# New order tables, PSUM banks and end lists for an attention and routing kernel that runs four engines in software-pipelined steps

### What is the reference?

```python
x = layernorm(x + attn(x))       # 16 heads of 8; q, k rms-normed; tanh softcap 50; causal softmax; w_o
x = layernorm(x + ffn(x))
# ffn: router weight per token; the top 64 set a threshold; the 63 above it are gathered,
# rms-normed, attended among themselves (rope, mask), passed through w1, gelu, w2,
# scaled by their router weight and put back; the other tokens keep x
```

### What does the change do?

Only tables change: the half step and the place in it of the side operations on TensorE, VectorE and GpSimd, the banks and their readers, and the lists for the end. GpSimd's end list and ScalarE's tables stay. No instruction is added or left out. The layer norm at the end of a pair's work (late.ln) goes from the third iteration after it to the end of the second. The end lists and most bank entries are left out here.

```diff
 PE_ORDER = (
-    ["fin.y0T/1@-1"], ["att.S0@-2", "prep.qk0/1@0", "att.S1@-2", "pv.4/1@-1"],
-    ["pv.5/1@-1", "route.thr/1@-2"], ["pv.6/1@-1", "pv.7/1@-1"],
-    ["prep.qk1/1@0", "att.P0@-2"], ["prep.v/1@0"],
-    ["fin.y1T/1@-1"], ["att.P1@-2", "fin.yT/1@-1", "att.PV@-2"],
-    [], ["fin.wo/1@-1"],
-    ["pv.0/0@0", "pv.1/0@0", "pv.2/0@0"], ["pv.3/0@0", "att.oT@-2"],
-    ["att.wo@-2", "route.wrow/0@-1"], ["att.h2T@-2"],
-    [], ["prep.xT/0@1", "att.w1@-2"],
-    ["route.won/0@-1", "prep.qk0/0@1", "prep.qk1/0@1"], ["fin.y0T/0@0", "pv.4/0@0", "route.wrow/1@-1"],
-    ["pv.5/0@0", "pv.6/0@0"], ["route.thr/0@-1", "pv.7/0@0", "route.won/1@-1"],
-    ["prep.v/0@1"], ["fin.y1T/0@0", "late.w2@-2"],
-    ["sel.gather@-1"], ["sel.gather1@-1"],
-    [], ["fin.yT/0@0", "late.sc0@-2", "late.sc1@-2", "fin.wo/0@0", "pv.0/1@0"],
-    [], ["pv.1/1@0", "sel.ET@-1", "pv.2/1@0", "pv.3/1@0", "sel.hnT@-1"],
-    ["sel.qkv@-1"], ["sel.R@-1", "sel.R1@-1", "sel.R2@-1", "sel.R3@-1", "sel.qkT@-1"],
-    ["sel.RT@-1"], ["prep.xT/1@1", "sel.msel@-1"],
+    ["att.S0@-2"], ["att.S1@-2", "route.thr/1@-2"],
+    ["pv.4/1@-1", "pv.5/1@-1"], ["pv.6/1@-1", "pv.7/1@-1", "prep.qk0/1@0", "prep.qk1/1@0"],
+    ["prep.v/1@0"], ["fin.y1T/1@-1", "att.P0@-2"],
+    [], ["att.P1@-2", "fin.yT/1@-1"],
+    ["att.PV@-2"], ["route.wrow/0@-1", "fin.wo/1@-1"],
+    ["pv.0/0@0", "att.oT@-2", "prep.xT/0@1", "pv.1/0@0"], ["att.wo@-2", "pv.2/0@0", "pv.3/0@0"],
+    [], ["att.h2T@-2"],
+    ["att.w1@-2"], ["prep.qk0/0@1", "route.won/0@-1"],
+    ["fin.y0T/0@0", "route.wrow/1@-1"], ["route.thr/0@-1", "prep.qk1/0@1"],
+    ["pv.4/0@0", "pv.5/0@0"], ["pv.6/0@0", "pv.7/0@0", "route.won/1@-1"],
+    ["fin.y1T/0@0", "prep.v/0@1"], ["sel.gather@-1"],
+    ["late.w2@-2", "fin.yT/0@0"], ["sel.gather1@-1"],
+    ["fin.wo/0@0"], ["late.sc0@-2", "sel.R@-1", "late.sc1@-2"],
+    ["pv.0/1@0", "pv.1/1@0", "pv.2/1@0", "sel.ET@-1", "pv.3/1@0", "sel.R1@-1"], ["sel.hnT@-1", "sel.R2@-1"],
+    ["sel.qkv@-1", "sel.R3@-1"], ["prep.xT/1@1", "sel.qkT@-1", "fin.y0T/1@0"],
+    ["sel.RT@-1"], ["sel.msel@-1"],
 )
 
 VE_ORDER = (
-    ["sel.msel@-2", "fin.y0/1@-1", "att.sc0@-2"], ["att.mx0@-2", "att.sc1@-2", "att.mx1@-2"],
-    ["prep.qk0/1@0", "fin.x1/0@-1", "route.coef/1@-2", "att.den@-2", "prep.qk1/1@0"], ["fin.yU1/1@-1"],
-    ["att.PT0@-2", "prep.v/1@0", "prep.ss/1@0", "fin.y1/1@-1"], ["att.PT1@-2", "prep.root1/1@0"],
-    ["prep.root2/1@0", "prep.qkn/1@0", "fin.yT/1@-1", "late.ln@-3", "prep.hi/1@0"], ["route.w/0@-1"],
-    ["att.o@-2", "fin.res/1@-1", "att.oT@-2", "fin.ln/1@-1"], ["route.row/0@-1", "att.x1f@-2"],
-    ["att.ss@-2", "fin.root1/1@-1", "att.root1@-2", "att.root2@-2", "att.hn@-2"],
-    ["fin.root2/1@-1", "route.win/0@-1", "att.h2T@-2"],
-    ["late.root1@-3", "fin.x1/1@-1", "prep.xT/0@1"], ["att.h@-2", "route.w/1@-1", "fin.yU0/0@0"],
-    ["route.rank/0@-1", "prep.qk0/0@1", "prep.qk1/0@1", "fin.y0/0@0"], ["att.hp@-2"],
-    ["route.row/1@-1", "route.win/1@-1", "route.coef/0@-1"], ["att.g@-2"],
-    ["fin.yU1/0@0"], [],
-    ["route.rank/1@-1", "late.root2@-3", "prep.v/0@1"], ["fin.y1/0@0", "late.norm@-3", "late.proc@-2"],
-    ["prep.ss/0@1", "prep.root1/0@1", "sel.xs@-1"], ["prep.root2/0@1", "prep.qkn/0@1", "fin.yT/0@0", "sel.ss@-1"],
-    ["late.z0@-2", "sel.root1@-1", "sel.root2@-1", "sel.hn@-1"], ["prep.hi/0@1", "late.z1@-2"],
-    ["fin.res/0@0"], ["sel.ET@-1", "sel.hnT@-1"],
-    [], ["sel.qkv@-1", "fin.ln/0@0"],
-    ["fin.root1/0@0", "fin.root2/0@0", "sel.R@-1", "sel.qkT@-1", "fin.yU0/1@0"], ["sel.RT@-1", "prep.xT/1@1"],
+    ["sel.msel@-2", "att.sc0@-2", "att.mx0@-2", "att.sc1@-2"],
+    ["fin.x1/0@-1", "att.mx1@-2", "route.coef/1@-2", "fin.yU1/1@-1", "prep.qk0/1@0", "att.den@-2"],
+    ["prep.qk1/1@0", "prep.v/1@0", "fin.y1/1@-1", "att.PT0@-2", "route.w/0@-1"], ["att.PT1@-2"],
+    ["prep.ss/1@0", "fin.yT/1@-1"], ["prep.root1/1@0", "prep.root2/1@0", "prep.qkn/1@0", "att.o@-2"],
+    ["prep.hi/1@0"], ["route.row/0@-1", "fin.res/1@-1", "att.oT@-2", "prep.xT/0@1", "att.x1f@-2", "fin.ln/1@-1"],
+    ["att.ss@-2", "att.root1@-2", "fin.root1/1@-1", "att.root2@-2"],
+    ["fin.root2/1@-1", "att.hn@-2", "route.win/0@-1"],
+    ["att.h2T@-2", "late.root1@-3", "fin.x1/1@-1"], ["fin.yU0/0@0", "att.h@-2", "route.w/1@-1"],
+    ["prep.qk0/0@1"], ["route.rank/0@-1"],
+    ["att.hp@-2"], ["fin.y0/0@0", "route.row/1@-1"],
+    ["route.coef/0@-1", "route.win/1@-1", "late.root2@-3", "prep.qk1/0@1"],
+    ["fin.yU1/0@0", "route.rank/1@-1", "att.g@-2"],
+    [], ["fin.y1/0@0", "prep.v/0@1"],
+    ["late.norm@-3"], ["late.proc@-2", "prep.ss/0@1", "fin.yT/0@0"],
+    ["prep.root1/0@1"], ["sel.xs@-1", "prep.root2/0@1", "fin.res/0@0", "sel.ss@-1", "late.z0@-2", "fin.ln/0@0"],
+    [], ["sel.root1@-1", "sel.root2@-1"],
+    ["late.z1@-2", "prep.qkn/0@1", "sel.hn@-1"],
+    ["prep.hi/0@1", "sel.ET@-1", "sel.hnT@-1", "fin.yU0/1@0", "sel.qkv@-1", "sel.R@-1"],
+    ["prep.xT/1@1"], ["fin.root1/0@0"],
+    ["fin.root2/0@0", "sel.qkT@-1", "fin.y0/1@0"], ["sel.RT@-1", "late.ln@-2"],
 )
 
 POOL_ORDER = (
     ["sel.zb@-2", "route.xw/0@-1"], [],
-    ["prep.sq/1@0"], [],
-    [], [],
-    [], [],
-    [], ["prep.lo/1@0"],
-    [], [],
-    ["route.xw/1@-1"], [],
-    [], [],
-    ["att.hh@-2", "prep.sq/0@1", "att.hu@-2"], [],
-    [], [],
+    [], ["prep.sq/1@0"],
+    [], [],
+    [], [],
+    ["prep.lo/1@0"], [],
+    [], [],
+    [], ["route.xw/1@-1", "att.hh@-2"],
+    [], [],
+    [], ["att.hu@-2"],
+    [], ["prep.sq/0@1"],
     [], [],
     [], [],
     [], ["prep.lo/0@1"],
...
 BANK = {
     "att.P0": "a",
-    "att.P1": "a",
-    "att.PV": "a",
+    "att.P1": "m",
+    "att.PV": "m",
     "att.S0": "m",
-    "att.S1": "m",
+    "att.S1": "a",
     "att.h2T": "a",
-    "att.oT": "m",
-    "att.w1": "a",
-    "att.wo": "a",
-    "fin.wo/0": "a",
+    "att.oT": "a",
+    "att.w1": "m",
...
```

More of the change, by code:

```diff
@@ L213 @@
 PE_LAST = (
[L214 to L218, removed]
@@ L219 @@
-    "sel.RT@-1", "sel.msel@-1", "att.S0@-1", "att.S1@-1", "att.P0@-1", "att.P1@-1", "att.PV@-1", "att.oT@-1",
-    "att.wo@-1", "att.h2T@-1", "att.w1@-1", "late.w2@-1", "late.sc0@-1", "late.sc1@-1",
+    "att.S0@-2", "att.S1@-2", "route.thr/1@-2", "pv.4/1@-1", "pv.5/1@-1", "pv.6/1@-1", "att.P0@-2", "att.P1@-2",
+    "pv.7/1@-1", "route.wrow/0@-1", "fin.y1T/1@-1", "att.PV@-2", "fin.yT/1@-1", "att.oT@-2", "att.wo@-2",
+    "fin.wo/1@-1", "route.won/0@-1", "att.h2T@-2", "att.w1@-2", "route.thr/0@-1", "route.wrow/1@-1",
@@ L221 @@
+    "sel.gather@-1", "late.w2@-2", "route.won/1@-1", "late.sc0@-2", "sel.gather1@-1", "sel.ET@-1", "late.sc1@-2",
+    "sel.R@-1", "sel.hnT@-1", "sel.R1@-1", "sel.qkv@-1", "sel.R2@-1", "sel.R3@-1", "sel.qkT@-1", "sel.RT@-1",
+    "sel.msel@-1", "att.S0@-1", "att.S1@-1", "att.P0@-1", "att.P1@-1", "att.PV@-1", "att.oT@-1", "att.wo@-1",
+    "att.h2T@-1", "att.w1@-1", "late.w2@-1", "route.thr/1@-1", "late.sc0@-1", "late.sc1@-1",
 )
 VE_LAST = (
-    "late.ln@-3", "sel.msel@-2", "late.root1@-3", "late.root2@-3", "fin.y0/1@-1", "att.sc0@-2", "att.mx0@-2",
@@ L225 @@
[L225 to L234, removed]
@@ L235 @@
-    "att.hp@-1", "att.g@-1", "late.proc@-1", "route.coef/1@-1", "late.z0@-1", "late.z1@-1", "late.ln@-1",
-    "late.root1@-1", "late.root2@-1", "late.norm@-1",
+    "sel.msel@-2", "att.sc0@-2", "att.mx0@-2", "route.coef/1@-2", "att.sc1@-2", "att.mx1@-2", "fin.x1/0@-1",
+    "att.den@-2", "route.w/0@-1", "att.PT0@-2", "fin.yU1/1@-1", "late.root1@-3", "att.PT1@-2", "route.row/0@-1",
+    "fin.y1/1@-1", "late.root2@-3", "route.win/0@-1", "att.o@-2", "fin.yT/1@-1", "att.oT@-2", "late.norm@-3",
+    "att.x1f@-2", "att.ss@-2", "att.root1@-2", "fin.res/1@-1", "att.root2@-2", "route.rank/0@-1", "att.hn@-2",
@@ new lines @@
+    "fin.ln/1@-1", "fin.root1/1@-1", "att.h2T@-2", "fin.root2/1@-1", "fin.x1/1@-1", "att.h@-2", "route.w/1@-1",
+    "att.hp@-2", "route.row/1@-1", "att.g@-2", "route.win/1@-1", "late.proc@-2", "route.rank/1@-1", "late.z0@-2",
+    "sel.xs@-1", "sel.ss@-1", "sel.root1@-1", "sel.root2@-1", "sel.hn@-1", "sel.ET@-1", "sel.hnT@-1", "late.z1@-2",
+    "sel.qkv@-1", "sel.R@-1", "sel.qkT@-1", "sel.RT@-1", "route.coef/0@-1", "late.ln@-2", "sel.msel@-1",
+    "att.sc0@-1", "att.mx0@-1", "att.sc1@-1", "att.mx1@-1", "att.den@-1", "att.PT0@-1", "att.PT1@-1",
@@ L237 @@
+    "late.root1@-2", "att.o@-1", "att.oT@-1", "att.x1f@-1", "att.ss@-1", "att.root1@-1", "att.root2@-1",
+    "att.hn@-1", "late.root2@-2", "att.h2T@-1", "late.norm@-2", "att.h@-1", "att.hp@-1", "att.g@-1", "late.proc@-1",
+    "route.coef/1@-1", "late.z0@-1", "late.z1@-1", "late.ln@-1", "late.root1@-1", "late.root2@-1", "late.norm@-1",
 )
@@ L249 @@
     "att.P0": "a",
-    "att.P1": "a",
-    "att.PV": "a",
+    "att.P1": "m",
+    "att.PV": "m",
     "att.S0": "m",
-    "att.S1": "m",
+    "att.S1": "a",
     "att.h2T": "a",
-    "att.oT": "m",
-    "att.w1": "a",
-    "att.wo": "a",
-    "fin.wo/0": "a",
+    "att.oT": "a",
+    "att.w1": "m",
+    "att.wo": "m",
+    "fin.wo/0": "m",
     "fin.wo/1": "m",
@@ L264 @@
     "fin.yT/0": "m",
```

(229 more changed lines are left out.)

### What does the profiler show before the change?

How to read it: one execution, slowest core, us unless ns; L and a number is a source line. 1 busy time by engine, 2 the same in 40 slices (tenths; PEclk the granted TensorE clock), 3 DMA queues, 4 the chain that set the end, 5 groups by cost and what they waited for, 6 DMA issues and landing times.

```text
span 821.6 us, 16681 instructions
## 1 busy us (share of the span) xinstructions
PE 630.7 (77%) x6576; PEld 370.6 (45%) x6576; DVE 600.1 (73%) x1681; ACT 549.6 (67%) x403; POOL 395.8 (48%) x399
## 2 busy tenths in 40 slices
PE   3467767779778987898788987899798978974852
PEld 2223333344445454554455454646454544534532
DVE  4542728677778688968887788959896888699664
ACT  0478787888868897679767886978776977900000
POOL 5263536445644664547545574465544744241102
PEclk9567777799879997989878987998798976976855
DMA  6321212106030503030403112040303030100000
GB/s 192 65 46 33 46 33 38 40 16 167 1 77 2 128 3 77 28 65 14 66 14 64 42 19 60 28 77 2 65 28 65 2 65 2 40 1 26 1 26 26
DMA packets 96910, 36.72 MB, mean 45 GB/s; under 512 B 68018, under 2 KB 94146, under 8 KB 96834
## 3 DMA queue, kind: packets, MB, share of 16 engines
q1 hardware_dynamic: 96834, 35.67, 19.6%
HBM read 14.69 MB, written 4.19 MB: 23 GB/s over the span
## 4 chain that ended last, share of the span: by engine, by line
PE 50%; DVE 25%; ACT 12%; issue 8%; POOL 5%; DVEq 0%; POOLq 0%
PE ps_y L1386 16%; ACT pr L899 8%; PE ps_s L1367 6%; ACT pr L910 4%; POOL k_wide L799 3%; PE ps_a L1420 3%; PE ps_m L1420 3%; DVE wins L1125 3%; PE ps_m L1498 2%; PE ps_m L1448 2%; PE ps_a L1448 2%; DVE v_aug L1023 2%; PE ps_m L1393 2%; PE ps_m L1546 2%; PE ps_a L1583 1%
## 5 line engine op out<-in xcount | busy, mean ns | idle before, releaser
L899 ACT ACTIVATE pr<-ps_s 128x1024 f32<-128x1024 f32 (+1 forms) x256 | 278.0, 1127 | 126.5 <-PE ps_s L1367 85.0
L910 ACT ACTIVATE pr<-pr 128x2304 f32<-128x2304 f32 x128 | 271.6, 2122 | 1.8
L790 POOL TENSOR_TENSOR pr<-pr,tri 128x256 f32<-128x256 f32 (+2 forms) x192 | 146.4, 779 | 179.9 <-ACT pr L910 179.9
L1367 PE MATMUL ps_s<-q_st,k_st 32*64 32x512 f16 (+7 forms) x2048 | 131.7, 333 | 48.9 <-ACT pr L899 45.3
L1386 PE MATMUL ps_y<-pr,v_aug 128*32 128x512 f32 (+7 forms) x2048 | 158.7, 446 | 0.6 <-POOL pr L797 0.6
L1367 PEld LDWEIGHTS ps_s<-q_st,k_st 32*64 32x64 f16 x2048 | 53.1, 112 | 124.1 <-ACT pr L899 54.4
L1386 PEld LDWEIGHTS ps_y<-pr,v_aug 128*32 128x32 f32 x2048 | 58.4, 115 | 72.9 <-issue 53.0
L811 POOL TENSOR_TENSOR st<-qk,st 128x1024 f16<-128x1024 f32 x32 | 73.9, 2328 | 35.0 <-DVE st L1039 35.0
L799 POOL TENSOR_TENSOR k_wide<-qkT,head_of 128x1024 f32<-128x1024 f32 x16 | 30.1, 1903 | 53.0 <-DVE qkT L1208 53.0
L797 POOL TENSOR_TENSOR pr<-pr,tri 128x256 f32<-128x256 f32 x64 | 53.4, 835 | 0.0
L799 POOL TENSOR_TENSOR r<-x,rw_row 128x512 f32<-128x512 f32 x16 | 18.9, 1180 | 61.0 <-DVE x L1101 61.0
(11 more groups left out here) (305 smaller groups left out, 1147.0 us busy)
## 6 DMA issues: line engine op xcount, KB each, us to landing
...
q_st<-st SPq DMA_TRANSPOSE x16, 4.5
k_st<-st SPq DMA_TRANSPOSE x16, 4.7
```

What stands on the lines that cost most here:

```text
L790: return nc.gpsimd.tensor_tensor(buf, buf, tri[:, None, :].to_broadcast([P, blocks, 64]), ALU.mult)
L899: nc.scalar.activation(slots[:, first:first + step + 1:step, c0:c1], ps_s[:, p0:p0 + 2 * n].rearrange("p (m c) -> p m c", m=2), ACT.Tanh, ...
L910: nc.scalar.activation(slots[:, slot(n), :], slots[:, slot(n), :], ACT.Exp, scale=SOFTCAP)\
L1367: last = mm(ps_s[64 * s:64 * s + 64, col:col + S - 64 * kb], k_st[rows, k, gi // 2, 64 * kb:64 * kb + 64], q_st[rows, k, gi // 2, 64 * kb: ...
```

### How long did it take before?

| | |
|---|---|
| time, median of 3 | 823.66 us (823.02 to 823.66) |
| profiled execution | 823.54 us, span 821.6 us |
| TensorE busy | 630.7 us (77%) |
| VectorE busy | 600.1 us (73%) |
| ScalarE busy | 549.6 us (67%) |
| GpSimd busy | 395.8 us (48%) |
| 387 to 474 us, one pair: TensorE, VectorE, ScalarE, GpSimd busy | 73.4, 70.7, 67.0, 47.1 us |
| 735 to 822 us, the end: the same | 47.1, 59.2, 2.3, 13.2 us |

### Faster or slower?

New time over old: 0.9956, so close to no change.

The changed kernel took 819.29 us (median of 20, 814.75 to 824.91) against 823.03 us (median of 20) for the kernel before: ratio 0.9956, interval 0.9943 to 0.9968, so 3.7 us faster. The forecast was 813 us. A second set of the changed kernel alone gave 818.78 us, ratio 0.9924 (0.9888 to 0.9961). The first profiled execution (824.91 us) was the longest of its 20; the second (820.40 us) lies nearer to the median, so pairs are compared with the second where they differ.

What follows compares the result with a forecast made beforehand. TensorE's single order of work bounds a middle pair, with some 13 us of waits; about 2 us for each of seven or eight pairs, minus what new waits return, makes 10 us: 813 us, range 797 to 831.

Steps and rivals of the forecast that it cites:

- What new waits would give back: All pairs: what new waits return is subtracted from the sum of gains, with no size of its own; 10 us remain.
- 2 us to each of seven or eight pairs: Seven or eight pairs: the gains sum to about 2 us each, minus what new waits return.
- the change can gain only from waits and from durations that neighbours stretch: Whole kernel: every instruction stays, only its turn and bank move; a middle pair has some 13 us of TensorE waits.
- The wait of TensorE for the second transpose: Feed-forward part, wait for VectorE's hn, 3.9 us each: pv.2 and pv.3 put before it, counted as 1.5 us per pair.
- Spreading the mask product: sel.R to sel.R3 over four half steps: should shorten ScalarE's score waits, 69.2 us in four pairs; little on the path.
- ending such meetings: VectorE multiply beside GpSimd's tri product: ending such meetings saves roughly half a microsecond of path per pair, if at all.
- The end, after the last scores: The last 87 us, after the scores end: hold a long VectorE chain that gets no shorter.
- The case for slower: Each pair: TensorE could wait 1 us more, from VectorE's queue and h2T's place, giving about 832 us; slower 0.28.
- A longer queue of VectorE ahead of the transpose: Between x1f and hn: part of the slower case, in which TensorE could wait 1 us more per pair.
- The transpose placed directly before w1: h2T directly before w1: other part of the slower case, in which TensorE could wait 1 us more per pair.

### Why the forecast had the direction right and the size wrong

The change brought 3.7 us where about 10 were forecast. The first three pairs of batches gained 11.3 us. The four middle pairs (4 to 7 of the eight), from whose waits the forecast was worked out, gained nothing, and the last pair lost 8.2 us. Two causes took the gain back.

The larger one is TensorE's busy time in the last pair. The new order has 735 products there, 22 more than the kernel before, and they took 70.2 us instead of 64.6 at a mean granted clock of 0.82 (0.84 before). At a higher clock the loss is gone: with a single entry of VectorE's table moved the 735 products took 61.9 us at 0.93, with the same idle time (14.4 and 14.3 us), and the pair took 76.2 us instead of 84.6, against 76.4 in the kernel before. With dummy products put into two other waits of TensorE the pair took 76.5 us, at 0.96.

The other one is new waits in the middle pairs. TensorE's idle time there grew from 51.0 to 62.1 us in four pairs. One of these waits was tested. The new tables move the attention output product (att.PV) into the PSUM bank in which the projection of the attention layer (fin.wo) is the next product. VectorE empties that bank in an operation, att.o, which stands behind a long multiply of the projections in its own order, and TensorE idled 2.0 to 2.75 us in each middle pair. With att.o alone moved ahead of that multiply the wait was gone and the four pairs took 4.0 us less, with TensorE about as busy. The kernel took 805.5 us, 13 us less than the changed one; the first three pairs lost 2.4 us, and about 12 us came in the last pair and at the end, where the same number of products took less busy time. With VectorE's order left alone and one TensorE product moved into the wait the kernel took 809.7 us, 9 us less; here too most of the gain was busy time.

- What new waits would give back is the step that failed. The forecast gave 2 us to each of seven or eight pairs, 14 to 16 us, and left 10, so it put the new waits at 4 to 6 us in all, under 1 us per pair, from no row. In the middle pairs nothing of the 2 us was left. The wait before fin.wo grew from 4.6 to 10.2 us in four pairs, those before the two score products of the small attention part from 0.4 to 6.8 us, and that before the first feed-forward product (w1) from 4.6 to 7.0 us. The bank table and its list of readers were in the diff and were not followed through VectorE's order.
- The clock had no term. The forecast said that the change can gain only from waits and from durations that neighbours stretch, which takes TensorE's own time as fixed. It was not: the same products took 2.8 us less in a middle pair, beside a granted clock of 0.86 before and 0.90 now, and in the last pair of the new order the clock made 8 us of difference.
- The wait of TensorE for the second transpose was forecast to shrink by 1.5 us per pair, since work was put in front of it. It shrank from 3.85 to 2.5 us. This step held. The 2.41 us of that work were read from the same products of the pair's other batch; in their new place they took 2.48 us.
- That the direction was right is in part luck. The gain came in the first three pairs, about which the forecast argued nothing, and not in the middle pairs from which it took its numbers. Which wait gave those 11.3 us was not isolated.
- In the last pair the granted clock was 0.66 in a stretch of 21 us, so for much of it TensorE ran at the lower of its two levels, 1.2 instead of 2.4 GHz. It lay at 0.91 in the like stretch with att.o earlier. The wait before fin.wo is not by itself what makes that pair long: with a longer wait there, from a sum made twice, it took 78.7 us in the one execution traced, and with the wait left as it was and dummy products elsewhere 76.5 us. What decides where the clock falls is not shown.
- Spreading the mask product was to shorten ScalarE's waits for scores. They grew from 69.2 to 75.9 us in four pairs. This step missed, at no cost that can be told from the rest.
- VectorE and GpSimd lengthen each other's operations when they meet, and ending such meetings was to be worth half a microsecond per pair. Taking every operation's time above that of the shortest tenth of its shape in the whole trace, and the four middle pairs, VectorE's stretch grew from 5.0 to 7.9 us per pair while GpSimd's fell from 4.5 to 2.7. The cost changed sides and did not shrink: 9.6 before, 10.6 after. This step missed.
- The end, after the last scores, was expected to get no shorter; it went from 102.1 to 99.8 us.
- The case for slower had two parts. A longer queue of VectorE ahead of the transpose did not lengthen that wait; it got shorter. The transpose placed directly before w1 did: the wait before w1 grew from 1.2 to 1.8 us per pair. The two waits that grew more, before fin.wo and before the score products, it did not name.
